# Attention output added tile by tile inside the expert slots, scatters straight into the output

## The diff under test

- The scatters of the slots add straight into `out`, which is first filled with x; sum_rows, its read-back and the final write are gone. A bounds check drops the padding rows, which before went to spare rows of sum_rows.
- In each of slots 4 to 35 one attention tile is normalised, split, projected between the two layers, copied from PSUM and added into `out` by a scatter of its own. GpSimd waits for the slot's scatters to land before it issues the tile's, and the other way round.
- Slot 0 begins in the last chunk: its transposes come one chunk earlier, half of its layer 1 goes ahead of the last `inside`, and GpSimd splits its first weight. Slot 1's first weight and rows are loaded earlier. Buffers and PSUM banks move to make room.

```diff
@@ sync engine
-            sp.dma_start(sum_rows[0:NT * P].rearrange("(p t) d -> p (t d)", p=P),
+            sp.dma_start(out.rearrange("b (q t) d -> (b q) (t d)", t=NT),
                          x.rearrange("b (q t) d -> (b q) (t d)", t=NT)).then_inc(s["sums_x"], 16)
...
+            sp.wait_ge(s["across_done"], NT)
+            w1_load(1, 1)
+            rows_load(1, 1)
             sp.wait_ge(s["y_psum"], NT)
-            weights_load(1, 1)
-            rows_load(1, 1)
+            w2_load(1, 1)
...
             sp.wait_ge(s["pairs_out"], 32 * NS)
-            for hb in range(NT // 4):
-                sp.dma_start(sums[:, hb], sum_tiles[:, hb * 4:hb * 4 + 4, :]).then_inc(s[f"sums_in{hb}"], 16)
-            for q in range(NT // 2):
-                sp.wait_ge(s["out_sb"], q + 1)
-                sp.dma_start(out_tiles[:, q * 2:q * 2 + 2, :], sums[:, q // 2, q % 2 * 2:q % 2 * 2 + 2]).then_inc(s["out_done"], 16)
-            sp.wait_ge(s["out_done"], 16 * NT // 2)
+            sp.wait_ge(s["attn_out"], 16 * NT)
+            sp.wait_ge(s["sums_x"], 16)
@@ gpsimd
+            pool.wait_ge(s["w1_in0"], 16)
+            nc.gpsimd.tensor_copy(w1_r[0][:, 0], w1_raw[0]).then_inc(s["w1_h"], 1)
+            pool.wait_ge(s["w1_h"], 1)
+            nc.gpsimd.tensor_tensor(w1_r[0][:, 1], w1_raw[0], w1_r[0][:, 0].bitcast(F32), ALU.subtract).then_inc(s["w1_l"], 1)
...
+            def tile_scatter(t):
+                pool.wait_ge(s["o_sb"], t + 1)
+                pool.wait_ge(s["pairs_out"], 32 * (T0 + t))
+                fence()
+                nc.gpsimd.indirect_dma_start(
+                    out_rows, bass.IndirectOffsetOnAxis(ap=token_rows[:, t:t + 1], axis=0),
+                    o_sb[:, t % 2], None, compute_op=ALU.add).then_inc(s["attn_out"], 16)
+
             def rows_scatter(sl, par):
                 pool.wait_ge(s["ys_sb"], sl + 1)
-                pool.wait_ge(s["sums_x"], 16)
-                wait(pool, s["fence"], NT + sl)
-                nc.gpsimd.tensor_tensor(fence_out[:, 0:1], eps_col[:], eps_col[:], ALU.add).then_inc(s["fence"], 1)
+                wait(pool, s["attn_out"], 16 * (min(sl - T0, NT - 1) + 1))
+                fence()
                 for j in range(SJ):
                     nc.gpsimd.indirect_dma_start(
-                        sum_rows, bass.IndirectOffsetOnAxis(ap=pair_slot[:, par, j:j + 1], axis=0),
-                        ys[:, j * D:(j + 1) * D], None, compute_op=ALU.add).then_inc(s["pairs_out"], 16)
-
-            run_steps(pool, 0, NS, 2, NS - 1, rows_scatter)
+                        out_rows, bass.IndirectOffsetOnAxis(ap=pair_slot[:, par, j:j + 1], axis=0),
+                        ys[:, j * D:(j + 1) * D], None, bounds_check=NT * P - 1, oob_is_err=False,
+                        compute_op=ALU.add).then_inc(s["pairs_out"], 16)
...
+            for sl in range(NS):
+                if within(sl - T0, NT):
+                    tile_scatter(sl - T0)
+                rows_scatter(sl, sl % 2)
@@ scalar engine
-            w_high(0, 0, 0)
-            w_high(1, 0, 0)
-            chunk(NT, NT % 2)
+            xs_high(0, 0)
+            chunk(NT, NT % 2)
+            w_high(1, 0, 0)
...
+            def slot_step(sl, par, b=None):
+                if b is not None:
+                    wait(act, s["yn_l"], sl - T0 - 1)
                 if within(sl + 1, NS):
                     w_high(0, sl + 1, 1 - par)
+                if b is not None:
+                    normalise(sl - T0, par, b)
                 act.wait_ge(s[f"bias_in{par}"], (sl - par) * 16 + 32)
                 hidden(sl, par, 0)
+                if b is not None:
+                    normalised_high(sl - T0, par)
@@ tensor engine, chunk
                 if isinstance(i, int) and i == NT - 1:
-                    pe.wait_ge(s["s_f"], NT * NB)
-                    slot_transposes(0, 0)
+                    layer1(0, 0, (0, 1))
                 if within(i, NT):
                     inside(i, par)
                 if within(i + 1, NT):
                     scores(i + 1, 1 - par)
+                if isinstance(i, int) and i == NT - 2:
+                    pe.wait_ge(s["v"], NT)
+                    slot_transposes(0, 0)
@@ tensor engine, slots
+            def tile_projection(t, par):
+                pe.wait_ge(s["yn_h"], t + 1)
+                pe.wait_ge(s["yn_l"], t + 1)
+                wait(pe, s["o_sb"], t)
+                for m, (a, b) in enumerate(PASSES):
+                    for k in range(KC):
+                        last = pe.matmul(ps[:, 1, 0:D], yn_r[:, par, a, k], wo[:, b, k, :],
+                                         start=(m == 0 and k == 0), stop=(m == 2 and k == KC - 1))
+                last.then_inc(s["o_psum"], 1)
+
+            def slot_step(sl, par, with_tile=False):
                 layer1(sl, par)
                 if within(sl + 1, NS):
                     slot_transposes(sl + 1, 1 - par)
+                if with_tile:
+                    tile_projection(sl - T0, par)
                 layer2(sl, par)
@@ vector engine, slots
+            def slot_step(sl, par, with_tile=False):
                 if within(sl - 1, NS):
                     ys_gated(sl - 1, 1 - par)
                 if within(sl + 1, NS):
                     w1_low(sl + 1, 1 - par)
+                if with_tile:
+                    tile_low(sl - T0, par)
+                hidden_low(sl, par)
                 if within(sl + 1, NS):
                     xs_low(sl + 1, 1 - par)
+                if with_tile:
+                    tile_out(sl - T0, par)
+                if within(sl + 1, NS):
                     w2_low(sl + 1, 1 - par)
```

More of the change, by code:

```diff
@@ L52 @@
 GRP = 4
+T0 = 4
+H_BANK = (4, 5, 2, 3)
 NG = NT // GRP
@@ L119, in build @@
     xs_rows = nc.dram_tensor("xs_rows", [NS * SLOT, W], F32).ap()
-    sum_rows = nc.dram_tensor("sum_rows", [NT * P + SLOT, D], F32).ap()
-    sum_tiles = sum_rows[0:NT * P].rearrange("(t p) d -> p t d", p=P)
+    out_rows = out.rearrange("b t d -> (b t) d")
     x_tiles = x.rearrange("b (c p) d -> p (b c) d", p=P)
-    out_tiles = out.rearrange("b (c p) d -> p (b c) d", p=P)
     xs_slots = xs_rows.rearrange("(s p j) d -> s p (j d)", p=P, j=SJ)
@@ L168, in build @@
         expert_of = sb("expert_of", [P, NS], I32)
+        token_rows = sb("token_rows", [P, NT], I32)
         logits = sb("logits", [P, NT, E])
@@ L208, in build @@
         kq_f = ff(2, 2 * D)
-        v_pad = ff(2, H * 2 * DH)
         kq_t = ff(2, 2, KC * P)
         q_diag = ff(2, KC, QH * P)
+        v_pad = ff(2, H * 2 * DH)
         state_f = ff(KC, P)
@@ L228, in build @@
         assert ff.at == early
+        w2_raw.append(ff(FC * D))
+        assert ff.at <= after_route
+        ff.at = after_route
         w1_raw.append(ff(KC * F))
-        w2_raw.append(ff(FC * D))
         h_f = [ff(2 * SLOT), ff(2 * SLOT)] + [pair_chunk[i][:].rearrange("p k w -> p (k w)")[:, 0:2 * SLOT] for i in range(2)]
         ys = ff(SJ * D)
+        o_sb = ff(2, D)
+        yn_f = ff(2, KC, P)
         pair_slot = sb("pair_slot", [P, 2, SJ], I32)
@@ L238, in build @@
         w1_r[1], w2_r[1] = fr(2, KC * F), fr(2, FC * D)
[L242 to L246, removed]
+        yn_r = wq[:].rearrange("p s k n -> p (s k n)").rearrange("p (r s c i) -> p r s c i", r=2, s=2, c=KC)
         y_mv = sb("y_mv", [P, B, KC, 2])
@@ L265, in build @@
             "fence scat0 scat1 r_zero "
-            "gn_chain gn_avg_psum gn_var gn_std gn_ab yn_f yn_h yn_l o_psum sums_x sums_in0 sums_in1 sums_in2 sums_in3 sums_in4 sums_in5 sums_in6 sums_in7 "
+            "gn_chain gn_avg_psum gn_var gn_std gn_ab yn_f yn_h yn_l o_psum o_sb sums_x attn_out "
             "xs_in0 xs_in1 bias_in0 bias_in1 w1_in0 w1_in1 w2_in0 w2_in1 w1_h w1_l w2_h w2_l xst_psum xst_h xst_l "
-            "h_psum h_f h_h h_l ys_psum ys_sum ys_sb pair_slot pairs_out spare out_sb out_done"
+            "h_psum h_f h_h h_l ys_psum ys_sum ys_sb pair_slot pairs_out spare"
         ).split():
@@ L334, in expert, with w1_load @@
                 return bass.ds(sp.value_load(expert_of[0:1, bass.ds(sl, 1)], min_val=0, max_val=E - 1), 1)
-            def weights_load(sl, par):
+            def w1_load(sl, par):
                 e = expert(sl)
@@ L341, in weights_load, with w2_load @@
                 sp.dma_start(w1_raw[par], w1[e].rearrange("a p n -> (a p) n")).then_inc(s[f"w1_in{par}"], 16)
+            def w2_load(sl, par):
+                e = expert(sl)
                 wait(sp, s["w2_h"], sl - 1)
@@ L344, in weights_load @@
                 sp.dma_start(w2_raw[par], w2[e].rearrange("a p n -> (a p) n")).then_inc(s[f"w2_in{par}"], 16)
+            def weights_load(sl, par):
+                w1_load(sl, par)
+                w2_load(sl, par)
             def rows_load(sl, par):
@@ L418, in _, with fence @@
             run_steps(pool, 0, NT, 4, 28, chunk_scatter)
+            pool.wait_ge(s["w1_in0"], 16)
+            nc.gpsimd.tensor_copy(w1_r[0][:, 0], w1_raw[0]).then_inc(s["w1_h"], 1)
+            pool.wait_ge(s["w1_h"], 1)
```

(177 more changed lines are left out.)

## The computation

```python
xn = _layernorm(x)
# attention branch
attn = einsum('bihd,bjhd->bhij', q, k) * decay[None] / scale
y = einsum('bhij,bjhd->bihd', attn, v)
mean = y.mean(axis=(1, 3), keepdims=True)
var = y.var(axis=(1, 3), keepdims=True)
yn = (y - mean) / sqrt(var + EPS)
a = (yn.reshape(b, t, dm) * gn_weight + gn_bias) @ W_o.T
# expert branch: top 2 of softmax(xn @ gate_w.T + gate_b)
h = relu(einsum('nd,edh->neh', x_flat, w1) + b1)
f = einsum('ne,neo->no', dense_gate, einsum('neh,eho->neo', h, w2) + b2)
out = x + a + f
```

## Where the time went without the edit

| | |
|---|---|
| median of 3 runs | 775.05 us (773.28 to 775.52) |
| profiled execution, its own time | 775.6 us |
| its span in the trace | 773.8 us |
| TensorE busy, 6588 matmuls | 723.7 us, 94% of the span |
| VectorE busy | 585.8 us, 76% |
| ScalarE busy | 500.8 us, 65% |
| GpSimd busy | 278.0 us, 36% |
| chain of waits, TensorE's share | 88% |

### One profiled run, no edit

One profiled execution on the slowest core, in us unless ns is written; L12 is line 12 of the kernel. 1 busy time (PEld: TensorE's weight loads), 2 busy tenths in 40 slices (PEclk: granted clock), 3 DMA queues, 4 the chain that ended last, 5 costly groups with the idle time before them and its releaser, 6 DMA issues.

```text
span 773.8 us, 20048 instructions
## 1 busy us (share of the span) xinstructions
PE 723.7 (94%) x6588; PEld 672.3 (87%) x6588; DVE 585.8 (76%) x1025; ACT 500.8 (65%) x881; POOL 278.0 (36%) x223
## 2 busy tenths in 40 slices
PE   2957999999999789999999999999999999999967
PEld 1426888888888689999999999999999999999957
DVE  5867788878888677778777787877878878778545
ACT  3842434443444666877878778788787787877780
POOL 0013433333332023443543534435345354353320
PEclk9987999999999798999999999999999999999988
DMA  8995433333336575788887888888888888886249
GB/s 289 371 355 165 138 110 102 109 123 109 102 109 194 238 220 161 210 253 212 231 243 205 258 220 229 253 187 253 248 203 256 217 230 236 213 249 171 35 116 333
DMA packets 89047, 157.85 MB, mean 204 GB/s; under 512 B 26496, under 2 KB 66560, under 8 KB 78976
## 3 DMA queue, kind: packets, MB, share of 16 engines
q1 hardware_dynamic: 74720, 138.87, 55.0%
q0 software_dynamic: 14304, 18.69, 14.7%
HBM read 111.67 MB, written 37.37 MB: 193 GB/s over the span
## 4 chain that ended last, share of the span: by engine, by line
PE 88%; DVE 5%; issue 3%; DMA 2%; ACT 1%; POOL 0%; SPq 0%; POOLq 0%; DVEq 0%; ACTq 0%
PE ps L825 29%; PE ps L623 27%; PE ps L679 7%; PE ps L730 5%; PE ps L753 4%; PE ps L692 3%; PE ps L877 2%; PE ps L703 2%; PE ps L764 2%; PE ps L741 2%; PE ps L641 2%; PE ps L717 1%; PE ps L711 1%; DMA xn<-x 1%; PE ps L670 1%
## 5 line engine op out<-in xcount | busy, mean ns | idle before, releaser
L825 PE MATMUL ps<-arena_r 128*128 128x256 f32 x1872 | 236.2, 287 | 4.7 <-DVE arena_r L1114 3.9
L825 PEld LDWEIGHTS ps<-arena_r 128*128 128x128 f32 x1872 | 232.4, 196 | 5.2 <-issue 5.2
L623 PE MATMUL ps<-arena_r 128*128 128x256 f32 x1872 | 233.8, 284 | 0.0
L623 PEld LDWEIGHTS ps<-arena_r 128*128 128x128 f32 x1872 | 226.8, 192 | 0.1
L426 POOL TENSOR_TENSOR fence_out<-eps_col 128x1 f32<-128x1 f32 x39 | 78.6, 2017 | 282.0 <-DVE arena_f L1127 282.0
L480 ACT ACTIVATE arena_r<-arena_f 128x2048 fp32r<-128x2048 f32 x78 | 145.3, 1919 | 4.6 <-DMA arena_f<-w 4.6
L428 POOL DMA_INDIRECT sum_rows<-arena_f,pair_slot x78 | 123.8, 1588 | 18.1 <-issue 17.3
L562 ACT ACTIVATE arena_f<-ps,arena_f 128x256 f32<-128x256 f32 x156 | 65.2, 471 | 93.3 <-PE ps L825 71.4
L1143 DVE TENSOR_TENSOR arena_r<-arena_f,arena_r 128x2048 fp32r<-128x2048 f32 x39 | 89.4, 2292 | 34.7 <-ACT arena_r L480 34.7
L1155 DVE TENSOR_TENSOR arena_r<-arena_f,arena_r 128x512 fp32r<-128x512 f32 x78 | 55.8, 716 | 56.9 <-ACT arena_r L570 56.8
L1053 DVE TENSOR_TENSOR arena_f<-ps,cst 128x512 f32<-128x512 f32 x128 | 84.5, 682 | 18.0 <-PE ps L730 18.0
(11 more groups left out here) (132 smaller groups left out, 824.4 us busy)
## 6 DMA issues: line engine op xcount, KB each, us to landing
arena_f<-w SPq DMA_DIRECT2D x78, 1024.0 KB, 6.3
xs_rows<-spare_rows SPq DMA_DIRECT2D x39, 258.0 KB, 3.7
arena_f<-xs_rows SPq DMA_DIRECT2D x39, 258.0 KB, 3.8
pair_chunk<-xn SPq DMA_DIRECT2D x32, 256.0 KB, 2.6
arena_f<-b SPq DMA_DIRECT2D x39, 128.0 KB, 4.0
xn<-x SPq DMA_DIRECT2D x8, 512.0 KB, 8.8
x_chunk<-xn SPq DMA_DIRECT2D x32, 128.0 KB, 2.5
arena_f<-sum_rows SPq DMA_DIRECT2D x8, 512.0 KB, 7.5
```

The costliest lines, as they stand in the source:

```text
L623: last = pe.matmul(out_ap, lhs(a), rhs(b), start=start and n == 0, stop=stop and n == 2, **kw)
L825: last = pe.matmul(ps[:, 2 + hp, o * SLOT:(o + 1) * SLOT], w1_r[par][:, a, at:at + P], xs_r[:, b, k * SLOT:(k + 1) * SLOT], start=(m == 0 ...
```

## A guess before measuring

TensorE was taken to set the pace in the slot loop, but not behind it. 775 us, less 30 at the end, plus 23 for projection, less 3 at the slots' start, gave 766 us, range 758 to 784.

## On the chip

The changed kernel takes 937.86 us (median of 10 runs, 934.06 to 948.97) against 775.19 us before (773.16 to 775.77): a ratio of 1.21, 95% interval 1.2074 to 1.2126. It is slower by 163 us, and the time lies far outside the range of 758 to 784 us. The profiled execution took 945.45 us, its span 943.6 us.

A forecast was written before the change was run, and what follows sets the result against it.

The forecast's parts named there:

- The step that failed: Slot loop: fences expected mostly beside short VectorE work, so GpSimd's scatters and landings just fit a slot of about 12.7 us.
- the strongest way to slower: GpSimd's scatter-and-wait loop outgrows the slot: 32 slots lose 26 us, 791 us in all; chance of slower overall 0.24.
- The price of 0.8 us: Per slot, GpSimd's scatters, landings (10.9 us) and two fences were put 0.8 us above the slot.
- The fences: Two GpSimd fences per slot, mean 2.0 us each, expected to fall mostly beside short VectorE work.
- The other terms: Outside GpSimd's loop: 30 us saved at the end, 23 us added to slots, 3 us saved at their start.
- Projection inside the slots: In the slots: 192 projection matmuls at 120 ns add 23 us, all on TensorE's path.
- the tile's work: In the slots: ScalarE and VectorE get about 1 us more each per slot, taken by their idle time.
- The end: Behind the slots: 37.8 us removed, about 8 us of gating, fence, scatters and 4.5 us landing instead; 30 us saved.
- The start of slot 4: Start of the slots: half of slot 0's layer 1 fills the wait for the last scores; only 3 us counted.
- the sum of 766 us: Whole kernel: 775 - 30 + 23 - 3, about 765 to 766 us; chance of faster 0.66.

## Looking back

### Why the prediction was wrong

**The main cause.** In each of 32 slots the changed kernel scatters rows, waits until they have landed, scatters an attention tile, and waits again, and this loop grew longer than the slot. In the slot traced at 528 to 545 us the second row scatter landed 9.97 us behind its start, where a row scatter took 4.5 us in the median in the kernel before: two 1 MB weight loads were issued 0.9 and 2.2 us behind it, and its own instruction took 3.43 us in place of 1.56. The slot went from 11.95 to 18.1 us. With both waits taken away (tile scatters into a tensor of their own, so the attention is missing from the output) the kernel took 768.8 us in place of 937.9; with the waits kept and only the destinations apart, 961.9 us; with the waits kept and the weight loads cut to 64 KB, 774.1 us; with the waits kept and a second buffer for the gated rows, which brought the landings back to 4.3 to 4.8 us, 809.0 us. So most of the loss takes both, the waits and the late landing.

**The step that failed** was the last: that GpSimd's loop "just fits" a slot of 12.7 us, with each landing at 4.5 us. That figure came from a kernel in which the row scatters were issued between the weight loads. One slot of the kernel before (timeline, GpSimd and weight loads):

```profile
641.20 0.33 SPq L344 DMA_DIRECT2D arena_f<-w  x1
...
644.72 1.56 POOL L428 DMA_INDIRECT sum_rows<-arena_f,pair_slot  x1 [0.15 <-issue]
...
646.58 1.56 POOL L428 DMA_INDIRECT sum_rows<-arena_f,pair_slot  x1 [0.30 <-issue]
...
651.03 0.34 SPq L341 DMA_DIRECT2D arena_f<-w  x1
```

In the changed kernel the tile's scatter landed in 3.5 us but the second row scatter in 9.97 us, and one measured turn was 0.65 + 3.62 + 0.91 + 2.28 + 9.97 = 17.43 us. The forecast named this loop as the strongest way to slower, at 0.8 us above a slot and 791 us in all. The mechanism was right, but the excess was 18.1 - 12.7 = 5.4 us a slot, 174 us in all. The price of 0.8 us did not follow from its own terms either: 10.9 us of scatters and landings and two fences at the mean of 2.0 us make 14.9 us, 2.2 us above the slot. To fit, the fences and all gaps had to stay within 1.8 us.

**Why the landing was long.** Two things add up. Of the 9.97 us, 6.5 lie behind the end of the scatter's instruction, against 2.9 us (4.5 less 1.56) before; with the waits away, a tile scatter whose instruction took 1.56 us and which had two such loads behind it likewise landed late, in 6.9 us in the median. The other 1.9 us are the instruction itself, which ran beside a VectorE subtraction that had begun ahead of it; over the whole run the row scatters' instructions took 189.3 us against 123.8 us before, which makes, as an estimate, 2 us a slot.

That the loads fall there is a feedback that the forecast did not follow; it is read from the order of the traces and the code. VectorE may gate the next slot only when the row scatter has landed, as there is one buffer. Behind the gating, in its order, stands the copy of the row numbers, and the sync engine issues the next loads behind that copy. A late landing thus delays the loads until they meet the next scatter. Already the first tile's scatter, issued at 323.84 us in the same moment as a weight load (323.86), took 7 us to land, and the second row scatter behind it 10 us, with an instruction of 1.56 us, so it was late there without a held instruction. With a second buffer for the gated rows the landings fell to 4.3 to 4.8 us and the time to 809 us, so most of the loss hangs on the gating's wait for the landing; the weight loads then came at 576.59 and 577.96 us, between row scatters that were issued at 568.89 and 581.52 us. The rest, 13.6 us against 12.68 us a slot, is the loop with ordinary landings. The Trainium skill, DMA: Bandwidth & Descriptors, section "Queues, rings and completion order", says that each DMA engine takes turns between its queues packet by packet; the 9.8 us beside full loads (median of seven row scatters) and 4.1 us beside 64 KB ones fit that, but no run here shows the turns themselves.

**The fences** were not the danger that the forecast saw in them: 0.54 us in the mean, against 2.0 us before.

**The other terms held, with errors that cancelled.** The run without the two waits, at 768.8 us against 774.4 us for the kernel before beside it, lets them be read. Projection inside the slots cost 0.72 us a slot, 23 us, as forecast, and VectorE and ScalarE took the tile's work into their idle time. The end cost 12.5 us from the last matmul (752.7 to 765.2 us), not 8: 8.5 us lie behind the start of the last scatter (756.72 us), where the forecast had 4.5. So 25 us were saved there, not 30. The start of slot 4 moved 6.3 us ahead (317.82 to 311.56 us), not 3. 23 - 25.4 - 6.3 = -8.7 us, and the span went from 773.8 to 765.2 us. So the sum of 766 us was about right for a kernel without the loop, but by luck: in the run with 64 KB loads slot 4 began at 318.61 us, later than before, and the last section shows on what small difference this hangs.

**What stays open.** Both kinds of scatter add into the same rows of the output, so the waits cannot just be dropped there. The Trainium skill, DMA: Bandwidth & Descriptors, section "Rules for kernel authors", says that an addition by DMA beside another one to the same bytes can be lost, and no run here tried it. Nor was it tried whether another order of loads and scatters lets both add into one output at 12.7 us a slot, or what the loop takes when no VectorE subtraction holds up a scatter's instruction.

### What to carry to other kernels

A DMA's time to landing is no constant of the transfer: take it from a stage in which the same loads run beside it, and ask when those loads will be issued after the change. Where two streams wait for each other's landing, add up the whole turn, issue and landing of both, and compare it with the period of the stage; if it comes near, a late landing can lock it in: here the first turn already took 20.5 us (tile scatters at 323.84 and 344.30 us). A single buffer that is freed only by a landing ties the engine behind it, and all that this engine triggers, to that loop.

### What the runs showed of the hardware

- Of a GpSimd and a VectorE instruction that each read two operands from SBUF, the one that began second was held up until the first was done, and 0.1 us decided which. The changed kernel splits slot 0's first weight on GpSimd. First the run with short weight loads, then the one without the waits (timeline, GpSimd's subtraction and VectorE's state update):

```profile
245.44 4.56 POOL L434 TENSOR_TENSOR arena_r<-arena_f,arena_r 128x2048 fp32r<-128x2048 f32 x1
245.55 4.73 DVE L1109 SCALAR_TENSOR_TENSOR arena_f<-arena_f,cst 128x256 f32<-128x256 f32 x1
```

```profile
244.94 0.48 DVE L1106 SCALAR_TENSOR_TENSOR arena_f<-arena_f,cst 128x256 f32<-128x256 f32 x1
...
245.00 4.86 POOL L433 TENSOR_TENSOR arena_r<-arena_f,arena_r 128x2048 fp32r<-128x2048 f32 x1
```

  Where GpSimd began first, VectorE's 0.48 us became 4.73 us. TensorE then stood 3.01 us and ran from 252 to 256 us at a granted clock of 0.65, against 1.00 in the other run, and slot 4 began 7.1 us later (318.61 against 311.56 us), 0.6 us of which it was late before. The run with the destinations apart and the waits kept fell on this side too (4.78 us). The Trainium skill, SBUF — State Buffer, section "Who interferes with whom", states that a VectorE instruction with two SBUF inputs contends with a GpSimd instruction that reads SBUF, and that the order of issue decides which one blocks; the trace agrees.

- A scatter's instruction was held up in the same way. In the changed kernel (timeline) the second row scatter took 1.56 us when it began ahead of VectorE's 2.3 us subtraction, and 3.43 us when it began behind it:

```profile
333.62 1.56 POOL L453 DMA_INDIRECT out<-arena_f,pair_slot  x1 [0.30 <-issue]
334.01 2.29 DVE L1187 TENSOR_TENSOR arena_r<-arena_f,arena_r 128x2048 fp32r<-128x2048 f32 x1 [0.59 <-ACT arena_r L511]
...
350.82 2.28 DVE L1187 TENSOR_TENSOR arena_r<-arena_f,arena_r 128x2048 fp32r<-128x2048 f32 x1
351.10 3.43 POOL L453 DMA_INDIRECT out<-arena_f,pair_slot  x1 [0.30 <-issue]
```

- With TensorE's stalls came a lower clock: the mean granted clock was 0.87 from 350 to 860 us of the changed kernel, where TensorE stood before the tiles' projections, and 1.00 (2.4 GHz) in the same stage (350 to 700 us) without the waits, where it never stood. Layer 2 took 6.84 us behind a stall of 3.34 us before the projection, and 5.92 us in the run without the waits. The loop was GpSimd's, so no run shows that this added to the time.
